# Pre-norm decoder layer on one core: another order of the self attention's products, of the query/key weight products, and of the first loads

### Which function is being tuned?

```python
# x: (4, 256, 256), ctx_512: (4, 1601, 64), all fp32
x = x + attn(layernorm(x), w_qkv, b_qkv, w_out, b_out)      # 1 head of width 256
# latent cross attention, 16 heads, D_CQ = 192, D_C = R = 64
xn    = layernorm(x)
q_hk  = (xn @ Wq.T).reshape(b, s, 16, 128)
q_big = einsum('bshk,hkq->bshq', q_hk, w_kc_q)
q_r   = einsum('bshq,hqr->bhsr', q_big, W_qr)
k_r   = einsum('bld,hdr->bhlr', kv_rope, W_kr)              # kv_rope = ctx_512 with rope
attn  = softmax(einsum('bhsr,bhlr->bhsl', q_r, k_r))
ctx_c = einsum('bhsl,bld->bhsd', attn, kv_rope)
x = x + einsum('bhsd,hkd->bshk', ctx_c, w_kc_kv).reshape(b, s, 2048) @ Wo.T
# mixture of 16 experts, the best 2 of each token, beside a shared expert
x = x + moe(layernorm(x))
```

### Which lines change?

In the list, LT1.0, LT1.1 and QK.0 to QK.3 stand ahead of F.0; F.0 and F.1 come behind S.1, and the other F in pairs around the later jobs. LN2.0 moves up to stand between V.3 and N.3, and LE2.0 behind N.3. G.1 stands behind LT2.1, G.2 behind QP.0, G.3 between M.1 and M.2. QP.1 goes ahead of MT.0, with VectorE's part of it as a job QL.1 behind MR.0, and W.3 becomes the last job. W_qr is loaded in two halves, and it and W_kr behind W_qkv, the second half of x and the biases. GpSimd's first fills wait for the first layer norm.

```diff
-        early = """LN1.0 LE1.0 F.0 F.1 LT1.0 LT1.1 LN1.1 F.2 LE1.1 F.3 QK.0 QK.1 QK.2 QK.3 LT1.2 V.0 LT1.3 S.0 V.1 S.1
-                   QK.4 QK.5 N.0 T.0 QK.6 N.1 T.1 C.0 QK.7 C.1 V.2 O.0 S.2 O.1 N.2 S.3 V.3 N.3 T.2 F.4 F.5 T.3 C.2
-                   K.0 G.0 C.3 F.6 K.1 O.2 F.7 K.2 O.3 LN2.0 G.1 K.3 A.0 LE2.0 G.2"""
-        late = """G.3 LN2.1 LT2.0 LT2.1 LE2.1 QP.0 A.1 M.0 A.2 M.1 M.2 A.3 M.3 M.4 W.0 M.5 M.6 LT2.2 M.7 W.1 M.8 M.9 LT2.3
-                  M.10 M.11 W.2 M.12 M.13 W.3 M.14 M.15 MX.0 MT.0 MR.0 QP.1"""
+        early = """LN1.0 LE1.0 LT1.0 LT1.1 LN1.1 QK.0 LE1.1 QK.1 QK.2 QK.3 V.0 LT1.2 S.0 V.1 LT1.3 S.1 F.0 F.1
+                   QK.4 QK.5 N.0 T.0 QK.6 N.1 T.1 C.0 QK.7 C.1 V.2 O.0 S.2 O.1 N.2 S.3 V.3 LN2.0 N.3 LE2.0 T.2 F.2 F.3 T.3 C.2
+                   K.0 G.0 C.3 F.4 F.5 K.1 O.2 F.6 F.7 K.2 O.3 A.0 K.3"""
+        late = """LT2.0 LT2.1 LN2.1 G.1 LE2.1 QP.0 G.2 M.0 A.1 M.1 G.3 M.2 M.3 A.2 M.4 LT2.2 M.5 M.6 A.3 M.7 LT2.3 M.8 M.9 W.0
+                  M.10 M.11 W.1 M.12 M.13 W.2 M.14 M.15 MX.0 QP.1 MT.0 MR.0 QL.1 W.3"""
...
-            load("wkr", wkr_sb[:, :, :], wkr)
-            load("wqr", wqr_sb[:, :, :], wqr)
             load("wqkv", wqkv_sb[:, :, :], wqkv)
             load("x1", x_sb[:, 4:8, :], x[:, 4:8, :])
             sp.dma_start(bqk_sb[:, :], bqk).then_inc(loads["bias"], 16)
             sp.dma_start(bvo_sb[:, :, :], bvo).then_inc(loads["bias"], 16)
+            load("wkr", wkr_sb[:, :, :], wkr)
+            for i in range(2):
+                load(f"wqr{i}", wqr_sb[:, 4 * i:4 * i + 4, :], wqr[:, 4 * i:4 * i + 4, :])
...
                     if i == 0:
                         arrived(pe, "wkr")
-                        arrived(pe, "wqr")
                     u, t = divmod(i, 2)
+                    if i % 4 == 0:
+                        arrived(pe, f"wqr{i // 4}")
...
+            pool.wait_ge(s_xn, 1)
             link(nc.gpsimd.memset(ones64[:, :], 1.0))
...
+                elif kind == "QL" or (kind == "QP" and i == 0):
+                    query_low(i)
                 elif kind == "QP":
-                    query_low(i)
+                    pass
```

More of the change, by code:

```diff
@@ L164, in arrived @@
             eng.wait_ge(loads[name], 16)
-        names = ["x0", "x1", "consts", "wqkv", "bias", "wout", "wkr", "wkckv", "wqr", "gate", "rope"]
-        names += [f"wkcq{i}" for i in range(4)] + [f"wq{i}" for i in range(4)] + [f"wo{i}" for i in range(4)]
+        names = ["x0", "x1", "consts", "wqkv", "bias", "wout", "wkr", "wkckv", "gate", "rope"]
+        names += [f"wkcq{i}" for i in range(4)] + [f"wq{i}" for i in range(4)] + [f"wqr{i}" for i in range(2)] + [f"wo{i}" for i in range(4)]
         for n in names:
@@ L174, in build @@
         ld_y = [sem(f"ld_y{i}") for i in range(4)]
-        early = """LN1.0 LE1.0 F.0 F.1 LT1.0 LT1.1 LN1.1 F.2 LE1.1 F.3 QK.0 QK.1 QK.2 QK.3 LT1.2 V.0 LT1.3 S.0 V.1 S.1
-                   QK.4 QK.5 N.0 T.0 QK.6 N.1 T.1 C.0 QK.7 C.1 V.2 O.0 S.2 O.1 N.2 S.3 V.3 N.3 T.2 F.4 F.5 T.3 C.2
-                   K.0 G.0 C.3 F.6 K.1 O.2 F.7 K.2 O.3 LN2.0 G.1 K.3 A.0 LE2.0 G.2"""
-        late = """G.3 LN2.1 LT2.0 LT2.1 LE2.1 QP.0 A.1 M.0 A.2 M.1 M.2 A.3 M.3 M.4 W.0 M.5 M.6 LT2.2 M.7 W.1 M.8 M.9 LT2.3
-                  M.10 M.11 W.2 M.12 M.13 W.3 M.14 M.15 MX.0 MT.0 MR.0 QP.1"""
+        early = """LN1.0 LE1.0 LT1.0 LT1.1 LN1.1 QK.0 LE1.1 QK.1 QK.2 QK.3 V.0 LT1.2 S.0 V.1 LT1.3 S.1 F.0 F.1
[3 more added lines that the diff above has]
+                  M.10 M.11 W.1 M.12 M.13 W.2 M.14 M.15 MX.0 QP.1 MT.0 MR.0 QL.1 W.3"""
         early, late = ([(a, int(b)) for a, b in (w.split(".") for w in text.split())] for text in (early, late))
         jobs = early + late
-        OTHER = ("LN1", "LN2", "LE1", "LE2", "QP", "M", "MX", "MT", "MR", "N")
+        OTHER = ("LN1", "LN2", "LE1", "LE2", "QP", "QL", "M", "MX", "MT", "MR", "N")
         evac_by = {"LT1": "act", "QK": "act", "V": "dve", "S": "act", "T": "act", "C": "dve", "O": "dve", "F": "act",
```

### What does the profiler show before the change?

The page is one execution under the profiler, slowest core; times in us unless marked ns, Lnnn a source line. Parts: engine busy times, 40 slices in busy tenths (PEclk is TensorE's granted clock), DMA queues, the critical chain, the costliest instruction groups (busy, mean ns, idle before and its releaser), DMA issues.

```text
span 873.3 us, 10196 instructions
## 1 busy us (share of the span) xinstructions
PE 798.6 (91%) x3588; PEld 440.0 (50%) x3588; DVE 493.7 (57%) x698; ACT 385.2 (44%) x753; POOL 428.6 (49%) x218
## 2 busy tenths in 40 slices
PE   5999897999999999999999999999799998649992
PEld 3688443444445444444544444454344366527771
DVE  4247764766765677676567767646775244202223
ACT  2334434555452556545255554525354544114441
POOL 5100039657548474664767557555566810433331
PEclk9999998999999999999999999999899999969996
DMA  9420370000000000000000000000000060143315
GB/s 297 117 98 1 139 295 0 1 1 1 1 20 1 1 1 1 1 0 20 1 30 1 1 1 1 1 1 1 0 1 1 0 265 1 52 137 104 104 50 174
DMA packets 14626, 41.95 MB, mean 48 GB/s; under 512 B 2384, under 2 KB 8912, under 8 KB 14256
## 3 DMA queue, kind: packets, MB, share of 16 engines
q1 hardware_dynamic: 12320, 35.12, 11.9%
q0 software_dynamic: 2256, 6.18, 1.9%
HBM read 34.00 MB, written 11.32 MB: 52 GB/s over the span
## 4 chain that ended last, share of the span: by engine, by line
PE 82%; DVE 5%; ACT 4%; POOL 3%; issue 3%; DMA 2%; SPq 0%; ACTq 0%; POOLq 0%; DVEq 0%
PE ps L433 21%; PE ps L418 14%; PE ps L421 10%; PE ps L463 8%; PE ps L783 4%; PE ps L449 3%; PE ps L601 3%; PE ps L804 3%; ACT big L850 2%; DVE mxp L1182 2%; PE ps L509 2%; POOL sorted_x L1118 2%; PE ps L477 2%; PE ps L680 1%; POOL big L1070 1%
## 5 line engine op out<-in xcount | busy, mean ns | idle before, releaser
L850 ACT ACTIVATE big<-ps 128x512 f32<-128x512 f32 (+1 forms) x416 | 225.5, 593 | 260.0 <-PE ps L421 248.8
L1182 DVE TENSOR_REDUCE mxp<-ps 128x1 f32<-128x804 f32 x256 | 246.1, 991 | 100.4 <-PE ps L465 100.2
L1070 POOL TENSOR_TENSOR big<-big 128x1024 f32<-128x1024 f32 x96 | 252.0, 2625 | 76.3 <-ACT big L850 70.5
L433 PE MATMUL ps<-big,kvn 128*64 128x512 f32 (+1 forms) x832 | 203.0, 606 | 0.0
L418 PE MATMUL ps<-arr 128*128 128x512 f32 (+1 forms) x416 | 187.8, 451 | 12.1 <-ACT big L850 12.1
L421 PE MATMUL ps<-arr 128*128 128x512 f32 (+1 forms) x416 | 166.0, 399 | 0.2 <-DMA arr<-mrow 0.2
L1066 POOL TENSOR_TENSOR big<-big 128x1024 f32<-128x1024 f32 x16 | 38.1, 2384 | 208.3 <-ACT big L850 208.3
L418 PEld LDWEIGHTS ps<-arr 128*128 128x128 f32 (+1 forms) x416 | 77.0, 185 | 88.1 <-ACT big L850 48.0
L463 PE MATMUL ps<-arr 64*128 64x402 f32 x256 | 96.2, 421 | 10.8 <-DVE mxp L1182 9.0
L463 PEld LDWEIGHTS ps<-arr 64*128 64x128 f32 x256 | 42.2, 186 | 116.3 <-issue 78.0
L433 PEld LDWEIGHTS ps<-big,kvn 128*64 128x64 f32 (+1 forms) x832 | 49.8, 136 | 95.4 <-issue 78.9
(11 more groups left out here) (161 smaller groups left out, 809.2 us busy)
## 6 DMA issues: line engine op xcount, KB each, us to landing
wgu_sb<-in_wgu SPq DMA_DIRECT2D x1, 5632.0 KB, 16.7
big<-in_wdn SPq DMA_DIRECT2D x1, 4096.0 KB, 12.7
sorted_x<-in_blank SPq DMA_DIRECT2D x1, 3999.0 KB, 25.0
big<-sorted_x SPq DMA_DIRECT2D x31, 129.0 KB, 2.3
big<-in_wq SPq DMA_DIRECT2D x4, 512.0 KB, 18.2
big<-in_wo SPq DMA_DIRECT2D x4, 512.0 KB, 5.3
big<-placed_y SPq DMA_DIRECT2D x8, 256.0 KB, 4.7
kraw<-in_ctxk SPq DMA_DIRECT2D x4, 416.0 KB, 6.3
```

Of the source, the lines that this page charges most:

```text
L433: last = mm(ps[64 * r:64 * r + 64, 2, :], kvn[0:m, (g // UNITS) % 2, kt, :], probs[0:m, n % 4, r * 512:r * 512 + 512], start=kt == 0, stop ...
L850: acts(probs[0:m, n % 4, half * 512:half * 512 + 512], ps[0:m, half, :], ACT.Exp).then_inc(s_exp, 1)
L1070: nc.gpsimd.tensor_tensor(accP, accP, probs[:, n % 4, :], ALU.add).then_inc(s_addP, 1)
L1182: V.reduce_max(mxp[:, t, half:half + 1], ps[:, 4 + 2 * half:6 + 2 * half, 0:CW], AX.XY).then_inc(s_mrd, 1)
```

### What were the times without the change?

| | before |
|---|---|
| median of 3 runs | 877.04 us |
| the profiled execution's own time | 875.13 us |
| its span in the profile | 873.3 us |
| mean granted clock of TensorE | 0.968 |
| TensorE busy | 798.6 us (91%) |
| VectorE busy | 493.7 us (57%) |
| ScalarE busy | 385.2 us (44%) |
| GpSimd busy | 428.6 us (49%) |
| TensorE's share of the chain that ended last | 82% |

### What was expected?

TensorE was taken to bound the job list from 9.25 to 75.8 us, only the maxima being shared with VectorE. Gains of -1.5 and -5.3 us and the costs summed to +7.0 us, 884, shaded to 883 us, range 876.5 to 888.

### Did it help?

The edit cost 1.8% of the run time.

The change makes the kernel slower: 892.67 us, the median of six runs (889.23 to 895.24), against 878.6 us for the kernel before on the same chip (872.96 to 881.35). The ratio of the executions is 1.0175, with a 95% interval of 1.0138 to 1.0211 (the two medians alone give 1.0160). The single times of one kernel scatter with the mean granted clock; in later sessions the kernel before ran from 871.4 us at 0.973 to 883.5 us at 0.959. The profiled execution of the changed kernel took 894.9 us (span 893.1, mean granted clock 0.950), that of the kernel before 875.13 us (873.3, 0.968).

The account below looks back on a forecast made before the run.

Parts of the forecast that it names:

- the list of costs: Across the job list: F's return +2.4, T.3 stall +5.1, slow clock +1.7, G.1 +0.8, VectorE gaps +2.1, QP.1 +1.7 us.
- the gaps among the maxima: Between early chunks M: G.3 and A products leave VectorE gaps of 1.2, 0.85 and 0.85 us, +2.1 us.
- the stall at the transposition: At T.3: TensorE's in-order queue waits for LN2.0, +5.1 us; half clock for about 3 us after idle, +1.7.
- The layer norm ahead of the softmax's scaling: On VectorE: LN2.0 ahead of N.3 makes TensorE wait at T.3, +5.1 us, plus +1.7 for the clock.
- The way out that the prediction named: T.3 stall short, gaps between maxima fill: about 874 us; chance of faster by over 0.5% 0.07.
- The earlier first product: At the start: QK.0 can start near 12.4 us instead of 15.58 but runs slowly for longer, -1.5 us.
- The weight products G out of the dense stretch and F back in: TensorE's dense stretch: G.1 to G.3 leave, -5.3 us; F.0 to F.3 return at the warm price, +2.4 us.
- G.1 ahead of the query projection: Ahead of QP.0: G.1 costs 0.8 us more than the wait it fills.
- The second query projection ahead of the transposed maxima: QP.1 ahead of MT.0 delays the row of maxima, the loads queued behind it and GpSimd: +1.7 us.

### Why the direction was right and the size was not

The prediction was 883 us, slower, with a range of 876.5 to 888; the kernel took 892.67 us against 878.6 us. The direction and the list of costs held; one term, the gaps among the maxima, was much too small.

**The main cause: half clock among the first maxima.** The prediction charged the new fillers between the early chunks with 2.1 us of gaps on VectorE. The stretch from the first chunk to the reduction of the maxima grew from 17.68 to 30.03 us, by 12.4 us. The granted clock stood at 0.50, which is 1.2 GHz, from about 84 to 108 us, while TensorE was busy all the time with weight products of 64-column matmuls (A and G), the chunks and a few transpositions. Such a weight product took 3.6 us there and 1.73 us at full clock. With the weight products alone placed about as in the change, and the clock at 1.00, the same stretch took 20.65 us, so about 3.0 us are the gaps that the prediction meant and 9.4 us the clock (that kernel had one W job more in the stretch). With the changed kernel's fillers swapped, so that the 256-column jobs W stand between the early chunks and A and G later, and nothing else, the clock stayed at 1.00 until the maxima were done, the stretch took 19.9 us, and the kernel 881.34 us, a ratio of 1.0060 to the kernel before instead of 1.0175: about 10 us less. The failed step is that the gaps were priced from jobs at full clock, and the clock was charged only behind the stall at the transposition, for 1.7 us.

The Trainium skill, "TensorE: Matmul & The Clock Gate", section "What's actually happening", says that the chip sets TensorE's clock, 1.2 or 2.4 GHz, by how busy the engine has lately been. The trace agrees on the two levels and on a fall in the 4.57 us wait for the softmax's scaling (0.50 in 57 to 60 us). The Trainium skill's same page, section "HAM oscillation — how this bites in real kernels" puts such falls down to idle time between bursts; here the clock stayed at 0.50 from 84 to 108 us with TensorE busy 3.00 us of every 3.00. With only the layer norm moved in the kernel before, one execution's clock fell at about 81 us, in a row of weight products and with no idle time since 66 us. On this point the measurement decides.

**The layer norm ahead of the softmax's scaling: right.** The first norm of the cross attention was moved ahead of the scaling on VectorE. Predicted 5.1 us of stall and 1.7 us of slow clock behind it. TensorE waited 4.57 us for the scaling, and the transposition and the context product behind it took 4.33 us (1.09 + 3.24) instead of 2.36 (0.63 + 1.73). With this edit alone on the kernel before the time rose by a ratio of 1.0069, about 6 us; taking it out of the kernel whose fillers were already swapped brought the ratio from 1.0060 to 0.9979, about 7 us, and the median from 881.34 to 874.99. The way out that the prediction named, a short stall and filled gaps, did not come.

**The earlier first product: right, and a little under-sized.** QK.0, the first query/key projection, started at 12.35 us as predicted, 3.2 us earlier. The prediction feared that the early QK jobs would run slowly for longer and booked only -1.5; they took 8.93 us where they had taken 9.10. Then 1.33 us went into a wait for the second half's layer norm, and the first transposition of that half and V.0 were done at 25.00 us instead of 26.78, so -1.8. The wait came in two steps. In the new list ScalarE's part of that norm stands behind QK.0, so ScalarE took it up at 16.73 us, and VectorE waited 5.61 us for it. That put the norm's last operations beside GpSimd's rotation of the keys: an operation that takes 0.17 us took 1.94, and four that take 1.38 us together took 4.52.

```profile
16.14 0.69 ACT L918 ACTIVATE big<-ps,bqk_sb 128x512 f32<-128x512 f32 x1 [3.93 <-PE ps L510]
16.73 0.20 ACT L838 ACTIVATE lnw<-lnw 128x4 f32<-128x4 f32 x1
...
17.19 0.16 DVE L1151 TENSOR_TENSOR lnw<-lnw 128x4 f32<-128x4 f32 x1 [5.61 <-ACT lnw L839]
...
17.77 1.94 POOL L1046 TENSOR_TENSOR kvn<-kraw,kcos 128x832 f32<-128x832 f32 x1 [0.36 <-DMA kcos<-in_rope]
17.79 1.94 DVE L1154 TENSOR_TENSOR lnw<-lnw 128x4 f32<-128x4 f32 x1
...
19.77 4.52 DVE L1160 TENSOR_SCALAR xn<-x_sb,mv,lnw 128x256 f32<-128x256 f32 x4
24.34 0.66 PE L502 MATMUL ps<-ident,xn 128*128 128x128 f32 x4 [1.33 <-DVE xn L1160]
```

GpSimd's fills, now from 9.55 to 17.4 us, did not cost this norm anything: its one small operation beside them took 0.33 us instead of 0.17, ahead of the wait for ScalarE. In the profiled execution with the fillers swapped, whose list is the same up to the maxima, the rotation began at 18.27 us, behind those small operations, and TensorE didn't wait for the norm. So the 1.33 us depend on when the rotation starts. The Trainium skill, "SBUF — State Buffer", section "Who interferes with whom", states that VectorE in some modes shares a port with GpSimd that one of them holds for a whole instruction, and that a VectorE instruction with two inputs in SBUF contends with a GpSimd instruction that reads SBUF. These rows agree with that.

**The weight products G out of the dense stretch and F back in: right.** The transposition that opens the cross attention (LT2.0) started 1.5 us later than before, where -1.5 - 5.3 + 2.4 + 5.1 + 1.7 gives +2.4. From there to the first chunk of the maxima another 0.8 us went, as predicted for G.1 ahead of the query projection.

**The second query projection ahead of the transposed maxima: right, a little short.** Predicted +1.7; from the reduction to the DMA of the row 3.27 us passed instead of 0.84, so +2.4, part of it at a lower clock. The loads queued behind that row moved with it: GpSimd began the second batch's keys at 147.01 us instead of 129.00, and the loop carried the delay to the end.

**The rest nearly cancels.** With the layer norm put back behind the first weight product and the wide fillers first, all other edits of the change in place, the kernel took 874.99 us, a ratio of 0.9979 (0.9943 to 1.0016) to the kernel before. The terms predicted for those edits, without the gaps among the maxima, sum to -1.5 - 5.3 + 2.4 + 0.8 + 1.7 = -1.9 us.

What stays open is what brings the fall, and why it comes in some executions and not in others. In the kernel before, G.1, A.0, G.2 and G.3 ran one after another from 68.23 to 75.38 us at a clock of 1.00, so such a row doesn't always bring it. With the weight products moved and no stall, four executions of ten ran at 872 to 873 us with a mean clock near 0.970 and six at 882 to 886 us near 0.958. With the stall alone on the kernel before, four of ten lay at 885 us or above. The kernel before itself reached 0.955 and 883.3 us in one execution. With all edits of the change, all six of the changed kernel had a mean clock between 0.950 and 0.954. In the profiled executions the low clock among the maxima always began within or right behind a run of A and G jobs. That it is their narrow matmuls is not shown: no kernel with those jobs alone was tried, nor one in which only the width differed.

### What carries over to other kernels?

When fillers are moved between dependent jobs, look at the granted clock and not only at the busy time: a long row of narrow matmuls, even without a gap, stood at half clock here for 24 us, and wide jobs put ahead of them brought about 10 us back. Compare several executions, as one kernel showed both clocks. Before an operation is moved up on an in-order engine, find the operation behind it that another engine waits for; a layer norm of 5 us put ahead of a 0.8 us scaling cost 6 to 7 us. A change that gains a few microseconds in three places can lose them all in one, so time its parts alone.

### What did the runs show of the hardware?

The granted clock of TensorE was 0.50 for 24 us at a stretch with the engine busy throughout, and recovered at about 108 us, as the first 256-column job had run behind a row of 64-column ones. In another kernel's execution it fell from 1.00 to 0.50 at about 81 us, with the engine busy 3.00 of every 3.00 us since 66 us. The same program gave times 10 us apart, 871.8 to 873.3 us against 881.7 to 885.7 us, and the mean granted clock told the two groups apart (0.969 to 0.972 against 0.957 to 0.959). Among the kernel before's 44 runs of these sessions the same shows: those at 0.972 or above took 871.4 to 873.5 us, those at 0.962 or below 878.0 to 883.5 us.
